# Context stacks and value tables of two attentions made in the quantised layer, first transfers in four groups, a new table of places

## The chip, the cores and the metric

The kernel runs on one core of a Trainium2 chip. The metric is the device time of one execution in microseconds; the time before is the median of three runs.

## The reference, cut to what matters

Eight batches of 128 rows x 128 features go through four layers; every layer adds a gated attention-like block and a gated feed-forward block. What the change touches are the two cross attentions whose keys and values come from the context, which never changes:

```python
# layer 2: attention a (self, masked), then b (keys and values from the context)
a = _mha(inputs, inputs, inputs, Wk1, Wv1, Wq1, Wo1, bo1, masked=True)
a = _layernorm(inputs + a, g1, b1)
c = _mha(context_seq, context_seq, a, Wk2, Wv2, Wq2, Wo2, bo2, masked=False)
...
# layer 3: attention c
q = _split_heads(query @ Wq + bq, B, S)
k = _split_heads(key @ Wk + bk, B, S)      # key = value = the context
v = _split_heads(value @ Wv + bv, B, S)
score = jnp.einsum('bhqd,bhkd->bhqk', q, k) / np.sqrt(HEAD_DIM)
weights = jax.nn.softmax(score, axis=-1)
attn = jnp.einsum('bhqk,bhkd->bhqd', weights, v)
```

There are 16 heads of 8 features. Ahead of them stand, in this order: layer 0 (an attention with input and forget gates, taken from x and the context, and a mixture of eight experts), and layer 1 (an affine layer with the mean of the context, called the mean-pooled layer below, and a feed-forward block whose activations and weights are quantised by their largest absolute value, the quantised layer). Behind attention b comes a second mixture of eight experts, behind attention c a third, small one.

## The kernel before, in words

All tensors stay in SBUF; each engine runs one list of steps in one order, and semaphores connect them. A step is a stage with an item (a batch, an expert with a half of the batches). CHAINS lists which stages follow each other, ITEMS over what each chain runs, and PLACE gives every step its place: `schedule()` sorts the steps by it, and TensorE (PE), ACT, DVE and Pool each walk through this one list and do their part of every step. So an instruction that waits holds up all later steps of its engine. WARM names steps before which TensorE runs so many matmuls that compute nothing, on a bank that the step uses anyway; they keep the engine running where it would wait. `Banks` deals out the eight PSUM banks in turn. SyncE issues all loads in the order of the list `loads` and counts them by group; `loaded(engine, group)` waits until all of a group have landed. Context, tanh of the gates and all first weights are in the groups x and x0.

The attentions a, b and c (line numbers of the profile): the products q, k, v are split into a high and a low 16-bit half and laid out side by side ("stacked") in `qs` and `ks`, each head in 32 columns; ACT writes the high halves (L1130), DVE the low ones (`low`, L1385). TensorE transposes the stacks (`a_stack`, L1006: four transposes for the queries, four for the keys), ACT copies both into `qkT` in one 128x1024 copy (L1137). Scores are computed twice: once for the row maxima (`max`, L1016 and L1020, reduced on DVE, L1753), once transposed, with the maxima subtracted (`again`, L1030; `exp`, ACT L1319); on masked a Pool clears the upper half (L660). `av` multiplies with the value table `vA`, `back` transposes and divides, `wt` and `wo` apply the output weight.

For b and c, keys and values are ready early: the stage `ctx_kv` multiplies each context block with the four weights during the quantised layer, and ACT copies the 128x512 result to `ctx_kv` (in the place of the large weight's staging). In b the stage `b_kv` then stacks it: ACT copies the keys twice and the values into `vA`, DVE subtracts for the low half. In c the same happens inside `c_kv`. `ks` and `vA` are shared by a, b and c, so this happens in turn, between the attentions.

The quantised layer is a chain with four global maxima: `f1_scale`, `f1_up`, `f1_gate`, `f1_prod`, `f1_out`. For each, DVE reduces, TensorE broadcasts the maximum (L739), DVE computes the scale, and ACT and DVE round.

At the start ACT's first instruction is the tanh of the gates (L1142), which waits for group x0. TensorE transposes the context (L765) and the gate weights (L770), then each batch's normalised rows, and multiplies both with the gate weights (L800, L802); DVE's gate arithmetic starts at L1498. The stage `w1` transposes the weight of layer 1 and prepares all biases (ACT L1154, DVE L1461 to L1467).

Of the kernel before, what the change touches and what calls it, by code (L numbers as in the profile page):

```python
# [5 lines left out]
F32 = mybir.dt.float32  # L6
# [54 lines left out]
    "ck": ["ctx_kv"],  # L61
# [6 lines left out]
    "x2": ["f1_down", "x2_z", "x2_t", "a_kv"] + ["a_" + s for s in ATT[:-2]] + ["b_kv", "a_back", "a_wt", "a_wo", "a_norm", "b_qt", "b_q"]  # L68
# [6 lines left out]
BATCHES = [(b, b, b // HALF) for b in range(NB)]  # L75
EXPERTS = [((e, g), e, g) for g in range(FPS) for e in range(NE)]
HALVES = [(g, 0, g) for g in range(FPS)]
ITEMS = {
    "n0": BATCHES, "x0": BATCHES, "x1": BATCHES, "x2": BATCHES, "x3": BATCHES, "ck": BATCHES, "f0": EXPERTS, "f2": EXPERTS,
# [28 lines left out]
    "a_stack": [278, 281, 283, 288, 292, 303, 310, 331], "a_max": [284, 290, 293, 299, 306, 316, 327, 338],  # L108
# [51 lines left out]
for _m in "abc":  # L160
    UNITS |= {_m + "_kv": [] if _m == "b" else ["qkv"], _m + "_stack": ["qk"], _m + "_max": [f"s{i}" for i in range(4)],
              _m + "_again": ["q"], _m + "_exp": [f"t{i}" for i in range(4)], _m + "_av": ["av"], _m + "_back": ["back"],
              _m + "_wt": ["t"], _m + "_wo": ["wo"]}
# [1671 lines left out]
```

## Time and profile before

| what | value |
|---|---|
| timed runs | 457.86 us median of 3 (455.61 to 459.02) |
| profiled execution | 460.25 us, of which the span from first to last instruction is 458.3 us |
| busy, share of the span | TensorE 90%, weight loads 58%, DVE 82%, ACT 70%, Pool 49% |
| instructions | 11770 |
| loads and stores | 10.56 MB on one queue, 9.3% of the 16 DMA engines' time |

A matmul's end is modelled, and matmuls overlap, so a busy TensorE is not TensorE at its peak. Shares are means over stages with different limits. Times in rows are microseconds from the span's start, unless a column says ns.

### The profile page before, as it was taken

Reading aid. Unit: us, or ns where it says so; the run is one execution under the profiler, and the core shown is the slowest. Engines: PE = TensorE matmul, PEld = TensorE weight load, DVE = VectorE, ACT = ScalarE, POOL = GpSimd, SP = SyncE. Lnnn points to the kernel's source line nnn. Section 1 sums busy time; section 2 is a strip of 40 time slices with the busy share of each in tenths; the row PEclk is TensorE's granted clock in tenths of the full one; section 3 lists DMA queues with packets and bytes.
Section 4 is the critical chain, followed back from the end, with each engine's and each line's share of the span. In section 5 each row is a group of like instructions: output and inputs, shape, how many; then the busy total and the mean of one; then the engine's idle time right before and its main releaser. Section 6 shows DMA issues by size and latency. Waiting matters only on the chain.

```text
span 458.3 us, 11770 instructions
## 1 busy us (share of the span) xinstructions
PE 410.3 (90%) x4345; PEld 264.0 (58%) x4345; DVE 374.3 (82%) x1060; ACT 322.6 (70%) x675; POOL 223.8 (49%) x322
## 2 busy tenths in 40 slices
PE   1868998899999889937999999999989999999995
PEld 1745554556657654526656777775655666767442
DVE  7447999867979988878978998999998789898633
ACT  1369878755665347874899999887468579999360
POOL 6425779935566769112456521254675755212000
PEclk9999999999999989986999999999999999999898
DMA  5870000390000000000000000000000000000001
GB/s 178 264 69 20 1 1 2 103 249 2 1 1 1 2 0 1 1 0 0 2 3 1 4 4 3 3 2 1 3 0 2 2 2 1 4 2 3 0 1 47
DMA packets 26005, 11.31 MB, mean 25 GB/s; under 512 B 16359, under 2 KB 22877, under 8 KB 25949
## 3 DMA queue, kind: packets, MB, share of 16 engines
q1 hardware_dynamic: 25948, 10.56, 9.3%
q8 instruction: 36, 0.59, 0.5%
q14 instruction: 21, 0.16, 0.1%
HBM read 10.03 MB, written 0.52 MB: 23 GB/s over the span
## 4 chain that ended last, share of the span: by engine, by line
PE 49%; DVE 27%; ACT 11%; issue 6%; POOL 3%; DMA 2%; SPq 1%; DVEq 0%; ACTq 0%
PE psum L739 15%; PE psum L925 6%; PE psum L911 3%; PE psum L910 3%; PE psum L912 3%; DVE qs L1753 3%; POOL work L679 3%; DVE stats L1360 2%; PE psum L1020 2%; DVE z L1368 2%; PE psum L1006 2%; PE psum L1110 2%; DVE at L1654 2%; PE psum L1062 2%; DVE work L1642 2%
## 5 line engine op out<-in xcount | busy, mean ns | idle before, releaser
L598 POOL TENSOR_TENSOR rstd<-mv,mhalf 128x1 f32<-128x1 f32 x88 | 48.9, 559 | 111.3 <-DVE mv L1362 110.9
L679 POOL TENSOR_TENSOR work<-work 128x512 f16<-128x512 f32 x64 | 74.6, 1190 | 34.9 <-ACT work L1198 34.9
L739 PE MATMUL psum<-maskT,identb 128*128 128x512 bf16 x226 | 65.9, 389 | 2.0 <-DVE t L1564 2.0
L1753 DVE TENSOR_REDUCE qs<-psum 128x4 f16<-128x512 f32 x96 | 59.6, 688 | 3.8 <-PE psum L1020 3.4
L1248 ACT ACTIVATE work<-psum 128x512 f32<-128x512 f32 x64 | 37.2, 594 | 27.9 <-PE psum L912 26.5
L1137 ACT ACTIVATE phase<-psum 128x1024 f16<-128x1024 f16 (+2 forms) x60 | 51.0, 878 | 7.0 <-PE psum L739 5.3
L925 PE MATMUL psum<-wout,work 128*128 128x128 f16 x768 | 48.3, 220 | 4.1 <-POOL work L679 2.6
L1198 ACT ACTIVATE work<-work 128x512 f16<-128x512 f32 x64 | 38.7, 627 | 18.7 <-DVE work L1642 12.1
L925 PEld LDWEIGHTS psum<-wout,work 128*128 128x128 f16 x768 | 45.0, 98 | 9.9 <-POOL work L679 4.8
L1319 ACT ACTIVATE phase<-psum 128x512 f32<-128x512 f32 x96 | 50.2, 632 | 0.6 <-PE psum L739 0.2
L910 PE MATMUL psum<-zTh,split 128*128 128x512 f16 x128 | 49.0, 383 | 0.3 <-POOL zTl L684 0.3
L911 PE MATMUL psum<-zTl,split 128*128 128x512 f16 x128 | 49.0, 383 | 0.0
L912 PE MATMUL psum<-zTh,split 128*128 128x512 f16 x128 | 48.9, 382 | 0.0
L1642 DVE TENSOR_TENSOR work<-work,psum 128x512 f32<-128x512 f32 x64 | 41.8, 679 | 8.1 <-PE psum L912 4.7
L1654 DVE SCALAR_TENSOR_TENSOR at<-psum,gate,at 128x128 f32<-128x128 f32 x112 | 31.2, 341 | 5.7 <-PE psum L925 5.6
L739 PEld LDWEIGHTS psum<-maskT,identb 128*128 128x128 bf16 x226 | 21.5, 102 | 18.2 <-DVE t L1564 3.1
L1137 ACT ACTIVATE zT<-psum 128x128 f32<-128x128 f32 x64 | 18.0, 291 | 19.5 <-PE psum L752 19.0
L666 POOL TENSOR_TENSOR split<-stage_f,split 128x512 f16<-128x512 f32 x16 | 18.9, 1180 | 18.6 <-ACT split L1183 18.6
L1368 DVE TENSOR_SCALAR z<-x,mv,rstd 128x128 f32<-128x128 f32 x64 | 24.8, 392 | 2.6 <-POOL rstd L598 2.5
L660 POOL TENSOR_SCALAR_AFFINE_SELECT phase<-phase 128x512 f32<-128x512 f32 x32 | 19.3, 632 | 14.2 <-ACT phase L1319 14.2
L739 PE MATMUL psum<-phase,late 128*32 128x128 f32 x768 | 26.0, 276 | 0.2
L739 PEld LDWEIGHTS psum<-phase,late 128*32 128x32 f32 x768 | 19.4, 109 | 4.2 <-ACT phase L1319 1.0
(340 smaller groups left out, 937.3 us busy)
## 6 DMA issues: line engine op xcount, KB each, us to landing
stage_f<-in_L_ffn_W_in SPq DMA_DIRECT2D x1, 2048.0 KB, 11.9
stage_f<-in_L_ffn_w SPq DMA_DIRECT2D x1, 2048.0 KB, 8.6
x<-in_x SPq DMA_DIRECT2D x1, 512.0 KB, 4.2
c<-in_ctx SPq DMA_DIRECT2D x1, 512.0 KB, 5.6
w<-in_L_ffn_W SPq DMA_DIRECT2D x2, 256.0 KB
out<-x SPq DMA_DIRECT2D x8, 64.0 KB, 1.6
phase<-in_L_ffn_w_up SPq DMA_DIRECT2D x1, 192.0 KB
phase<-in_L_ffn_w_gate SPq DMA_DIRECT2D x1, 192.0 KB
```

The lines of the kernel that those rows point to most:

```text
L598: ch.do(pool.tensor_tensor(rstd[:, col:col + 1], mv[:, col, 1:2], mhalf[:, 0:1], ALU.pow), sem("rstd_ready"))
L679: ch.do(pool.tensor_tensor(hidl[:, n % 2, k, :], act[:, n % 2, k, :], hidh[:, n % 2, k, :], ALU.subtract), sem("hid_low"))
L739: return mm_(out, a, b_, start=True, stop=True)
L910: mm_(u, winh[stage[:2]][:, e, f:f + P], xh, start=True, stop=False)
L911: mm_(u, winh[stage[:2]][:, e, f:f + P], xl, start=False, stop=False)
L912: last = mm_(u, winl[stage[:2]][:, e, f:f + P], xh, start=False, stop=True)
L925: last = mm_(u[:, j * D:(j + 1) * D], h_[:, n % 2, k, j * P:(j + 1) * P], wout16[:, w_, e, k, :], start=(k == 0 and i == 0), stop=(k == 1 ...
L1137: ch.do(A(out, view(u), ACT.Copy), banks.freed(stage, b, name))
L1319: ch.do(A(pT[:, n % 2, j, :, :], u, ACT.Exp, scale=scale), banks.freed(stage, b, f"t{j}"))
L1642: ch.do(tt(act[:, n % 2, k, :], act[:, n % 2, k, :], u, ALU.mult), free_of(stage, b, f"g{k}"))
L1654: ch.do(stt(acc[:, bb, :], ps, s, acc[:, bb, :], ALU.mult, ALU.add), fr)
L1753: ch.do(v.tensor_reduce(groups(qs[:, b, :, 3 * DA:3 * DA + 1], 4)[:, j], u, AX.X, ALU.max, negate=True), free_of(stage, b, f"s{j}"))
```

## The change

Context keys and values of both attentions are stacked, transposed and laid out ahead, during the mean-pooled and the quantised layer:

- `ctx_kv` runs over 16 items (attention b or c, batch). TensorE computes 256 columns; ACT copies the keys to one of two buffers `ctxK` and the values straight into a table of their own, `ctxV`; Pool (no longer ACT and DVE) writes the high halves and the low half into `ks`.
- The new stage `ctx_t` (16 items) transposes the four key blocks, and ACT copies 128x512 into `ctxT`, which lies where `ctx_kv` lay. Pool's stacking for c waits for b's transposes of the same batch, and a's stacking on ACT waits for c's.
- `b_kv` is gone; `b_stack` and `c_stack` transpose the queries alone and copy 128x512; `c_kv` stacks only the queries. `max`, `exp` and `av` read keys from `ctxT` and values from `ctxV`.
- Pool clears `ctxV` and sets its ones in the step `w1`.
- The first loads form four groups (x, context, gate weights, the rest of x0); the two rows of the first group norm load ahead of the large weight, in a group gn. The tanh moves from ACT's head to the fifth batch's `x0_gate`. DVE's clearing of the first attention's stacks moves from the setup into the first `x0_split`.
- The fill-in matmuls read `identb` alone, so they may run before the masks exist; there are 293 instead of 226.
- PLACE is new throughout: all eight `x0_norm` first; `w1` from place 100 to 127, `router` from 112 to 103, `scale_rows` from 231 to 252, with steps up to 685 instead of 669.

```diff
-    "ck": ["ctx_kv"],
+    "ck": ["ctx_kv", "ctx_t"],
...
+LAYERS = [((l, b), NB * l + b, 0) for l in range(2) for b in range(NB)]
...
 PLACE = {
+    "x0_norm": [1, 2, 3, 4, 5, 6, 7, 8], "x0_z": [9, 11, 12, 15, 17, 24, 26, 29],
+    "x0_t": [10, 14, 16, 18, 19, 25, 28, 31], "x0_gate": [13, 20, 21, 22, 27, 30, 32, 34],
+    "x0_split": [23, 33, 40, 41, 47, 55, 64, 70], "x0_forget": [35], "split0": [36, 71, 80, 88, 95, 101, 102, 109],
...
+    "ctx_kv": [181, 194, 204, 206, 226, 240, 241, 249, 250, 253, 255, 258, 261, 262, 266, 267],
...
+    "w8": [216, 224, 235], "ctx_t": [217, 228, 239, 256, 257, 259, 263, 264, 265, 268, 269, 271, 272, 274, 275, 276],
+    "split_out": [220, 229, 234, 254, 270, 285, 287, 295], "f1_scale": [232],
+    "f1_up": [242, 243, 245, 246, 247, 248], "f1_gate": [251], "scale_rows": [252], "f1_prod": [260],
+    "f1_out": [273], "f1_down": [277, 278, 280, 282, 284, 289, 294, 308],
...
 WARM = {
+    ("setup", 0): 2, ("x0_t", 0): 1, ("x0_gate", 0): 4, ("x0_t", 1): 3, ("x0_t", 2): 3, ("x0_t", 4): 6,
+    ("x0_t", 5): 1, ("x0_t", 7): 2, ("x0_forget", 0): 8, ("x0_stack", 0): 8, ("x0_stack", 1): 1, ("x0_score", 0): 1,
...
+        ctxT = stage_f32[:, :].bitcast(F16).rearrange("p (b l j q) -> p b l j q", b=NB, l=2, j=4)
+        ctxK = sb("ctxK", [P, 2, D])
+        ctxVw = sb("ctxV", [P, 2, NB, HA * (DA + 1) + SLOTA - DA - 1])
...
+                elif stage == "w1":
+                    ch.do(pool.memset(ctxVw[:, :, :, :], 0.0))
+                    ch.sync()
+                    ch.do(pool.memset(ctxV[:, :, :, :, DA:DA + 1], 1.0), sem("ctxV_ones"))
+                elif stage == "ctx_kv":
...
+                    pool.wait_ge(sem("ctxK_ready"), n + 1)
+                    if l == 1:
+                        banks.filled(pool, "ctx_t", (0, bb), "k")
+                    k_ = ctxK[:, n % 2, :].rearrange("p (h d) -> p h d", h=HA)
+                    hi = ks[:, bb, :, 0:4 * DA].rearrange("p h (s d) -> p h s d", d=DA)[:, :, 0:3:2, :]
+                    ch.do(pool.tensor_copy(hi, bc(k_.unsqueeze(2), [P, HA, 2, DA])))
+                    ch.sync()
+                    ch.do(pool.tensor_tensor(ks[:, bb, :, DA:2 * DA], k_, ks[:, bb, :, 0:DA], ALU.subtract), sem("ctx_stacked"))
...
 +                elif stage == "ctx_t":
+                    l, bb = b
+                    pe.wait_ge(sem("ctx_stacked"), NB * l + bb + 1)
+                    u = as16(banks.take(pe, stage, b, "k"))
+                    for j in range(4):
+                        last = tr(u[:, j * P:(j + 1) * P], ks[:, bb, 4 * j:4 * j + 4, :].rearrange("p h s -> p (h s)"), ident16[:, :])
...
-                    for i, st in enumerate((qs, ks)):
+                    for i, st in enumerate((qs, ks) if m == "a" else (qs,)):
...
 -                    loaded(act_, "x0")
-                    ch.do(A(tg[:, :], tg[:, :], ACT.Tanh), sem("tg_ready"))
...
+                elif stage == "x0_gate" and b == HALF:
+                    loaded(act_, "x0")
+                    ch.do(A(tg[:, :], tg[:, :], ACT.Tanh), sem("tg_ready"))
...
                 elif stage == "ctx_kv":
-                    copy_free(stage, b, "u", ctx_kv[:, b, :, :], lambda u: u.rearrange("p (l d) -> p l d", l=4),
-                              (sem("win_split"), NE + b + 1))
...
+                    if n >= 2:
+                        act_.wait_ge(sem("ctx_stacked"), n - 1)
+                    ch.do(A(ctxK[:, n % 2, :], u[:, 0:D], ACT.Copy), sem("ctxK_ready"))
...
+                    ch.do(A(ctxV[:, l, bb, :, 0:DA], heads(u[:, D:2 * D]), ACT.Copy), banks.freed(stage, b, "u"))
+                elif stage == "ctx_t":
+                    l, bb = b
+                    copy_free(stage, b, "k", ctxT[:, bb, l, :, :], lambda u: as16(u)[:, 0:4 * P].rearrange("p (s q) -> p s q", s=4),
+                              (sem("win_split"), NE + bb + 1))
...
-                    copy_free(stage, b, "qk", qkT[:, b, :, :], lambda u: as16(u).rearrange("p (s q) -> p s q", s=8))
+                    n = 8 if stage == "a_stack" else 4
+                    copy_free(stage, b, "qk", qkT[:, b, 0:n, :], lambda u: as16(u)[:, 0:n * P].rearrange("p (s q) -> p s q", s=n))
```

## Rows read from the trace of the kernel before

**Rows 1.** Busy time by stretches; columns: stretch, length, engines, granted clock, DMA share, GB/s.

```profile
0.00:30.80 30.80, 15.00 (x67) 12.34 (x68) 18.47 (x65) 9.72 (x27) 13.53 (x44) 1.00 0.75 186
...
87.00:155.00 68.00, 65.25 (x586) 42.01 (x585) 57.01 (x145) 35.69 (x65) 42.07 (x40) 0.97 0.22 60
155.00:171.00 16.00, 14.23 (x82) 9.18 (x81) 14.13 (x50) 7.81 (x25) 12.55 (x18) 0.93 0.01 2
171.00:214.00 43.00, 32.57 (x126) 18.20 (x125) 35.02 (x64) 30.52 (x46) 13.76 (x16) 0.87 0.00 1
214.00:300.00 86.00, 84.50 (x1401) 60.59 (x1400) 77.13 (x220) 79.77 (x187) 36.00 (x64) 1.00 0.01 3
...
385.00:421.00 36.00, 34.93 (x639) 26.16 (x642) 32.19 (x94) 35.06 (x83) 7.30 (x15) 1.00 0.01 3
```

**Rows 2.** Groups of TensorE by shape, 214 to 300 us; busy, mean ns.

```profile
L739 PE MATMUL psum<-maskT,identb 128*128 128x512 bf16 x24 | 7.9, 380 | 0.0
...
L1006 PE MATMUL psum<-ident,ks 128*128 128x128 f16 x64 | 6.2, 219 | 0.0
```

**Rows 3.** Timeline of TensorE, fill-ins: start, length, idle before.

```profile
28.05 1.46 PE L739 MATMUL psum<-maskT,identb 128*128 128x512 bf16 x3
...
182.42 1.24 PE L739 MATMUL psum<-maskT,identb 128*128 128x512 bf16 x5
```

**Rows 4.** Timeline of the start.

```profile
3.43 1.76 DVE L1434 MEMSET phase<- 128x2048 f32 x1 [0.38 <-issue]
...
7.01 1.94 PE L765 MATMUL psum<-ident,c 128*128 128x128 f32 x8 [7.01 <-DMA c<-in_ctx]
...
12.02 0.21 ACT L1142 ACTIVATE tg<-tg 128x8 f32<-128x8 f32 x1 [9.95 <-DMA wg<-in_L_ffn_Wg]
...
14.21 0.58 PE L800 MATMUL psum<-wifT,cT 128*128 128x16 f32 x2 [1.05 <-POOL wifT L730]
...
22.57 0.23 DVE L1498 TENSOR_TENSOR gi<-psum,ifb 128x64 f32<-128x64 f32 x1 [4.60 <-PE psum L802]
```

**Rows 5.** Timeline around the transposed weight of the mean-pooled layer.

```profile
74.42 1.06 ACT L1154 ACTIVATE bias<-phase 2x1024 f16<-2x1024 f32 x1
...
75.38 1.21 DVE L1461 TENSOR_REDUCE cmean<-cT 128x8 f32<-128x1024 f32 x1
...
78.70 1.68 DVE L1467 SCALAR_TENSOR_TENSOR bias<-bias,ident,phase 2x1024 f16<-2x1024 f16 x1
```

**Rows 6.** Groups of Pool by shape, the whole span.

```profile
L673 POOL TENSOR_TENSOR wout<-wout 128x256 f16<-128x256 f32 x8 | 5.2, 666 | 0.0
...
L642 POOL TENSOR_TENSOR phase<-c,phase 128x128 f16<-128x128 f32 x8 | 3.4, 429 | 5.9 <-ACT phase L1172 5.9
...
L719 POOL MEMSET late<- 128x1336 f32 x1 | 1.2, 1212 | 2.1 <-DVE c L1679 2.1
```

**Rows 7.** Groups of ACT by shape, 214 to 300 us.

```profile
L1319 ACT ACTIVATE phase<-psum 128x512 f32<-128x512 f32 x57 | 29.9, 635 | 0.5 <-PE psum L739 0.2
L1137 ACT ACTIVATE phase<-psum 128x1024 f16<-128x1024 f16 x16 | 17.2, 1077 | 0.1
L1137 ACT ACTIVATE cmeanB<-psum 128x512 f16<-128x512 f16 x16 | 10.4, 648 | 0.3 <-PE psum L1030 0.2
...
L1130 ACT ACTIVATE ks<-stage_f 128x256 f16<-128x256 f32 x8 | 3.9, 482 | 0.0
...
L1300 ACT ACTIVATE late<-stage_f 128x128 f32<-128x128 f32 x8 | 3.0, 371 | 0.0
```

**Rows 8.** Waits: who waited for whom, us, times, longest.

```profile
ACT split L1274 <- DVE q_inv L1423: 7.3, 1, 7.3
```

**Rows 9.** Busy time in one stretch of the quantised layer.

```profile
200.00:210.00 10.00, 1.11 (x4) 0.96 (x5) 8.25 (x10) 3.34 (x5) 1.15 (x1) 0.64 0.00 0
```

**Rows 10.** Groups of DVE by shape, 214 to 300 us.

```profile
L1385 DVE TENSOR_TENSOR ks<-stage_f,ks 128x128 f16<-128x128 f32 x8 | 2.2, 279 | 0.2 <-ACT late L1300 0.2
```

**Rows 11.** Groups of ACT by shape, 385 to 421 us.

```profile
L1130 ACT ACTIVATE ks<-stage_f 128x256 f16<-128x256 f32 x5 | 2.3, 468 | 0.0
```

More of the change, by code:

```diff
@@ L160 @@
 for _m in "abc":
-    UNITS |= {_m + "_kv": [] if _m == "b" else ["qkv"], _m + "_stack": ["qk"], _m + "_max": [f"s{i}" for i in range(4)],
+    UNITS |= {_m + "_kv": ["qkv"] if _m != "b" else [], _m + "_stack": ["qk"], _m + "_max": [f"s{i}" for i in range(4)],
               _m + "_again": ["q"], _m + "_exp": [f"t{i}" for i in range(4)], _m + "_av": ["av"], _m + "_back": ["back"],
@@ L528, in gated_stack @@
             ("x0", wg0[:, :], t["L0_ffn_Wg"]),
+        ] + [("gn", rows[:, i, :], t[n].partition_broadcast(P)) for i, n in enumerate(vecs) if n.startswith("L0_")] + [
             ("win", win, t["L0_ffn_W_in"].rearrange("e h f -> h e f")),
-        ] + [("rows", rows[:, i, :], t[n].partition_broadcast(P)) for i, n in enumerate(vecs)] + [
+        ] + [("rows", rows[:, i, :], t[n].partition_broadcast(P)) for i, n in enumerate(vecs) if not n.startswith("L0_")] + [
             ("wout", wout[:, :, :, :], t["L0_ffn_W_out"].rearrange("e (c p) h -> p e c h", p=P)),
@@ L647, in _ @@
                     if b == 0:
-                        loaded(pool, "rows")
+                        loaded(pool, "gn")
                         pool.wait_ge(sem("tg_ready"), 1)
@@ L754, in _ @@
             for stage, b in order:
+                if stage == "setup":
+                    pe.wait_ge(sem("ident_ready"), 1)
+                    pe.wait_ge(sem("ident16_ready"), 2)
                 for _ in range(WARM.get((stage, b), 0)):
                     u = banks.take(pe, stage, b, psum_units(stage, b)[0])
-                    one(u, identb[:, :], maskT[:, :, :].rearrange("p h q -> p (h q)"))
+                    one(u.rearrange("p (h q) -> p h q", h=4), identb[:, :], bc(identb[:, :].unsqueeze(1), [P, 4, P]))
                 if stage == "setup":
-                    pe.wait_ge(sem("ident_ready"), 1)
-                    loaded(pe, "x")
+                    loaded(pe, "c")
                     for i in range(2):
@@ L1041, in _ @@
                                 r = 32 * i
-                                last = one(us[i][:, j * P:(j + 1) * P], qkT[r:r + n, b, 4 + j, :], q2T[r:r + n, pt_turn[m, b] % 2, j, :])
+                                last = one(us[i][:, j * P:(j + 1) * P], kT[r:r + n, j, :], q2T[r:r + n, pt_turn[m, b] % 2, j, :])
                                 if j == 3:
@@ L1055, in _ @@
                             h = 4 * i + j
-                            last = one(u[32 * i:32 * i + SLOTA, j * P:(j + 1) * P], vAw[:, b, h * (DA + 1):h * (DA + 1) + SLOTA], pT[:, n % 2, j, i, :])
+                            last = one(u[32 * i:32 * i + SLOTA, j * P:(j + 1) * P], values(m, b)[:, h * (DA + 1):h * (DA + 1) + SLOTA], pT[:, n % 2, j, i, :])
                     banks.fill(last, stage, b, "av")
@@ L1283, in _ @@
                     m = stage[0]
                     if m == "a" and b == 0:
-                        act_.wait_ge(sem("stacks_filled"), 1)
                         act_.wait_ge(sem("vA_ones"), 1)
-                    if m == "b":
-                        banks.filled(act_, "a_av", b, "av")
-                    else:
-                        u = banks.get(act_, stage, b, "qkv")
+                    u = banks.get(act_, stage, b, "qkv")
                     if m == "a":
-                        k_, v_ = u[:, D:2 * D], u[:, 2 * D:3 * D]
-                    else:
-                        banks.emptied(act_, "ctx_kv", b, "u")
-                        k_, v_ = (ctx_kv[:, b, {"b": 0, "c": 2}[m] + i, :] for i in range(2))
@@ L1297, in _ @@
-                    if m != "b":
-                        twice(qs[:, b, :, 0:2 * DA].rearrange("p h (s d) -> p h s d", d=DA), heads(u[:, 0:D]))
-                    twice(ks[:, b, :, 0:4 * DA].rearrange("p h (s d) -> p h s d", d=DA)[:, :, 0:3:2, :], heads(k_))
-                    ch.do(A(vA[:, b, :, 0:DA], heads(v_), ACT.Copy), sem(m + "_kv_high"))
+                        banks.filled(act_, "ctx_t", (1, b), "k")
+                    twice(qs[:, b, :, 0:2 * DA].rearrange("p h (s d) -> p h s d", d=DA), heads(u[:, 0:D]), sem("c_kv_high") if m == "c" else None)
@@ L1301, in _ @@
+                    if m == "a":
+                        twice(ks[:, b, :, 0:4 * DA].rearrange("p h (s d) -> p h s d", d=DA)[:, :, 0:3:2, :], heads(u[:, D:2 * D]))
+                        ch.do(A(vA[:, b, :, 0:DA], heads(u[:, 2 * D:3 * D]), ACT.Copy), sem("a_kv_high"))
                 elif stage == "b_q":
```

144 lines of the change are left out of this document (85 added, 59 removed), and 67 rows, old and new, of tables (PLACE, UNITS, WARM).

## The prediction

> **What bounds the kernel now.** I read the busy time of each engine by stretches first. Cut at the points where the chain of waits changes its character, there are nine stretches, six of which matter here [rows 1]: the start up to the first attention's first copy (0 to 30.8 us), the first experts (87 to 155), the mean-pooled layer (155 to 171), the quantised layer (171 to 214), the attentions a and b (214 to 300) and the attention c (385 to 421). No single engine bounds them all. The reader is to see three kinds. In the first experts TensorE is busy 65.25 of 68 us. In the quantised layer nobody is full: ACT 30.5, Pool 13.8 of 43 us, and the granted clock falls to 0.87. In a and b, and in c, three engines are nearly full at once: ACT 79.8, DVE 77.1, TensorE 84.5 of 86 us, and ACT 35.1, DVE 32.2, TensorE 34.9 of 36 us.
>
> Is TensorE the bound in a and b? Between its real work stand 24 fill-in matmuls [rows 2] that compute nothing and only keep it running; at (1.24 - 0.38) / 4 = 0.215 us each at the full clock [rows 3] they are 5.2 us that the planner had to spare. So TensorE is not full, and ACT, then DVE, are what is short there. The Trainium skill (Trainium Kernel Development and Optimization, Performance Expectations) says the same more generally: matmul busy time is a bad measure of how full TensorE is, weight-load busy time a better one; the trace agrees, with weight loads at 60.6 of 86 us. If TensorE were the bound all the same, a and b would gain no more than the 32 transposes that leave them, 32 x 6.2 / 64 = 3.1 us [rows 2], and the sum below would be 0.9 us smaller.
>
> Then I read the timeline of the start. TensorE has the context transposed by 7.01 + 1.94 = 8.95 us, but ACT, which copies it out, stands at its first instruction, the tanh, until 12.02: its wait covers every small load of its group, and the last of these lands then. The first gate matmul comes at 14.21 and the eight batches of gates run on TensorE until 22.57, when DVE, idle for 4.60 us, gets them [rows 4]: 8.3 us, 1.04 us a batch.
>
> **The change, part by part.** The sum is made against the profiled execution, 460.25 us (span 458.3 and 1.95 around it); the median of the timed runs is 457.86, and the difference that comes out is taken off that.
>
> *Start (0 to 30.8).* The tanh and its wait leave the head of ACT's queue, x no longer waits for the context, and the gate weights have a group of their own. ACT can copy the context from 8.95 instead of 12.02 (after three small instructions), so everything behind moves by up to 3.1 us. What could be late next: DVE, which gets some of the setup's memsets between the normalisations (the longest 1.76 us [rows 4]); it has 30.8 - 18.47 = 12.3 us free in this stretch [rows 1], and their place is behind the fifth normalisation, when TensorE still has batches to do, so they cost nothing; if that cover were gone, some 2.5 us. The rows of the first norm's gain now load ahead of the large weight; that one is needed only when the first attention begins and is pushed by two small loads: nothing. TensorE: 20 more fill-ins are queued before the gates are done, behind which all gates wait. At the full level they are 20 x 0.215 = 4.3 us, at the half level (1.2 instead of 2.4 GHz), where the matmuls of 28.05 still are, 20 x (1.46 - 0.60) / 2 = 8.6 us [rows 3], although the profile gives this stretch a granted clock of 1.00. TensorE is working from 7.0 us on in both cases and would now do so without a pause; I take it that the clock rises early and the gates get shorter as the fill-ins come in. Bounds -5 and +3.3 us (see the rivals); I take -3.1.
>
> *First attention's end.* The stage that transposes the mean-pooled layer's weight moves into the first experts. Before, its bias conversion, 1.06 us on ACT at 74.42, stood on the chain of waits, just ahead of the first expert's activation [rows 5]. -1.1 us (0 to -2).
>
> *First experts.* The same stage arrives here: four DVE instructions from 75.38 to 80.38, 5.0 us [rows 5], and on Pool two new memsets for the value tables, the longer 2672 / 1336 x 1.21 = 2.4 us [rows 6]. DVE has 11 us free, Pool 26 [rows 1]. Queued behind them are DVE's product and Pool's low half of the next expert, on which TensorE's second matmuls wait; PSUM holds more than one expert's worth, so most is covered. Not covered, 3 us. I take +0.8 (0 to +3).
>
> *Mean-pooled layer.* Five of the new context steps stand here, each with a copy and a subtraction on Pool. No row shows the copy; by the nearest, a 128x256 subtraction of 0.666 and a 128x128 one of 0.429 [rows 6], a step is 1.1 us. Three output splits (0.67 each) and one large split (twice as wide, some 1.2) leave. Net some 2.3 us into 3.45 free on Pool, but this Pool also computes each norm's reciprocal root, which DVE waits for at once, and these stand behind the steps. +0.5 (0 to +2.5).
>
> *Quantised layer.* The other eleven steps: 11 x 1.1 = 12.1 us into Pool's 29.2 free us. On ACT 22 small copies and 13 of 128x512 come, 7 of 128x512 go. ACT's instructions overlap: 57 of 0.635 are busy 29.9, so one costs 0.83 of its mean [rows 7]; a small one (0.371) 0.31, a large one (0.648) 0.54. 22 x 0.31 + 6 x 0.54 = 10.1 us into 12.5 free. The tight place is the wait before the last scale, where ACT is idle for 7.3 us [rows 8]: 8 small and 7 large copies stand there, 6.3 us. TensorE is idle for most of 200 to 210, and the granted clock falls to 0.64 [rows 9]; with transposes and fill-ins there, the matmuls behind may run at the full level, perhaps 1 us. Together 0 (-1.5 to +3).
>
> *Attentions a and b.* Each batch of b loses on ACT the key stack (0.482), the value table (0.371) and half of the large copy (1.077 - 0.648): 1.28 us, eight times 10.3 us of 79.8 [rows 7]; DVE loses 8 x 0.279 = 2.2 of 77.1 [rows 10]. DVE, 74.9 us, is then the busiest. If the stretch keeps the share that its busiest engine has now (79.8 / 86 = 0.93), it takes 80.5 us, -5.5; if DVE keeps its own share of 0.897, 83.5 us, -2.5. I take -4.0. Bounds 0 and ACT's whole relief, 10.3 x 0.83 = -8.5.
>
> *Attention c.* Five key stacks of c stand in this stretch [rows 11], so ACT loses 5 x 1.28 = 6.4 of 35.1, DVE 1.4 of 32.2. In the same two ways: 30.8 / 0.974 = 31.6 us, -4.4, and 30.8 / 0.894 = 34.4, -1.6. I take -3.0 (0 to -5.3).
>
> *The rest* (first attention, second experts, tail) keeps its work; the new table only reorders it: 0.
>
> Sum: -3.1 - 1.1 + 0.8 + 0.5 + 0 - 4.0 - 3.0 = -9.9 us, so 450.3 for the profiled execution and **448.0 us** at the median.
>
> **Rivals.**
> (1) ACT's relief turns into idle time, because DVE's in-order maxima set the pace: a and b gain only DVE's 2.2, c 1.4 us. Sum -6.5, 451.4 us. For it: DVE at 0.90 in both stretches. Against it: the b stacks on ACT sit in the stretch's first half, where a's batches still run behind ACT.
> (2) The start gains nothing. TensorE stays at the half level, and the 20 fill-ins stand in the way: 8.95 + 8.6 + 8 x 1.04 = 25.9 us against 22.57, +3.3 instead of -3.1. Sum -3.5, 454.4 us. For it: the fill-ins at 28.05 still show the half level [rows 3].
> (3) Slower: a step on Pool is dear. Its copy writes sixteen heads, twice eight columns each, and no such pattern is in the trace. With a price p, the quantised layer overruns by 11p - 29.2, the mean-pooled one by 5p - 6.6 us, since the reciprocal roots and the transposes stand behind. From p = 2.85 us on the change loses all it gains; at 3.5 it is 9.3 + 10.9 = +20.2 against -9.9, 468 us. Against it: 0.43 to 0.67 us for the widths concerned.
> (4) ACT's relief counts in full: -8.5 and -5.3 in the two stretches, sum -16.7, 441 us.
>
> **How the numbers follow.** Forecast 0.50, rival 1 0.17, rival 2 0.15, rival 4 0.10, rival 3 0.08. One per cent, 4.6 us, is about what a measurement of this kernel tells from no change (its runs spread over 3.4 us). Faster by over 1%, under 453.3 us: nearly all of the forecast, most of 1, a third of 2, all of 4: 0.79. Slower by over 1%: rival 3, 0.08. Between: 0.13. The range runs from 440 to 456: it takes in rivals 1, 2 and most of 4, and leaves out 3.
>
> **What would show it.** Start right: ACT's copies of the context by 9.5 us, the gates at DVE by 19.5 to 20. First experts right: no wait of TensorE's second matmuls for Pool above 1 us. Pool right: a step of 0.9 to 1.4 us, and ACT's wait before the last scale still there, shrunk. Attentions right: a and b in 80 to 84 us with ACT below 0.87 busy, c in 31 to 34 us. The prediction is wrong if the two attention stretches keep their length, or if the quantised layer grows by more than 3 us.

## The result

The changed kernel takes 460.86 us at the median of 20 runs (457.68 to 465.09), the kernel before 457.70 (455.21 to 460.59): ratio 1.0069, 95% interval 1.0048 to 1.009. It is slower by some 0.7%; 448.0 us were forecast, with a range up to 456. The profiled execution is one of the fastest of its 20 (457.74 us, span 455.7), while that of before (460.25) took longer than 19 of the 20 times of before: the two traces laid side by side show 2.6 us won where the medians show 3.2 us lost. So below each stretch is also compared with the profiles of the experiments that leave that stretch as it was.

The page of the changed kernel, its first lines:

```profile
span 455.7 us, 11985 instructions
...
PE 416.0 (91%) x4412; PEld 265.3 (58%) x4412; DVE 380.2 (83%) x1044; ACT 318.3 (70%) x683; POOL 243.1 (53%) x356
```

Busy time by stretches, as in [rows 1]: the start, the second half of the first experts, the quantised layer, a and b with the first half of the second experts, c.

```profile
0.00:30.80 30.80, 22.30 (x146) 14.09 (x146) 18.23 (x63) 13.64 (x30) 15.28 (x46) 0.94 0.66 182
105.00:156.50 51.50, 46.09 (x416) 29.43 (x415) 47.67 (x107) 26.37 (x51) 35.95 (x34) 1.00 0.00 1
...
171.50:214.00 42.50, 40.34 (x216) 22.56 (x215) 36.83 (x66) 37.18 (x73) 28.03 (x40) 1.00 0.00 1
214.00:354.00 140.00, 133.29 (x1819) 91.18 (x1818) 126.79 (x368) 110.53 (x249) 67.08 (x107) 1.00 0.01 2
388.00:421.00 33.00, 30.77 (x553) 23.23 (x550) 28.83 (x81) 29.18 (x70) 7.09 (x14) 0.95 0.01 3
```

The reader is to see that ACT got its relief and that the stretch did not get shorter for it (140.57 us against 137.49, in the table below): from 214 to 354 us ACT is busy 0.79 of the time, and TensorE 0.95 and DVE 0.91. In 105 to 156.5 DVE is now the busier of the two.

Timeline of the start, to be read against [rows 4]:

```profile
7.92 0.60 ACT L1191 ACTIVATE cT<-psum 128x512 f32<-128x512 f32 x1 [4.77 <-PE psum L803]
...
16.16 0.20 ACT L1203 ACTIVATE tg<-tg 128x8 f32<-128x8 f32 x1
...
18.20 0.23 DVE L1559 TENSOR_TENSOR gi<-psum,ifb 128x64 f32<-128x64 f32 x1 [0.24 <-PE psum L840]
```

The context is copied from 7.92 and DVE has the gates at 18.20, 4.4 us earlier than in [rows 4]. Pool's context step, by shape, as [rows 6], and the clearing of the value table:

```profile
L749 POOL TENSOR_TENSOR ks<-ctxK,ks 128x128 f16<-128x128 f32 x16 | 7.7, 482 | 1.3
L747 POOL CAST ks<-ctxK 128x256 f16<-128x256 f32 x16 | 7.6, 474 | 7.7 <-ACT ctxK L1339 7.7
L733 POOL MEMSET ctxV<- 128x2672 f32 x1 | 2.3, 2328 | 0.0
```

A step costs 0.474 + 0.482 = 0.96 us, and ACT's wait of 7.3 us before the last scale [rows 8] is filled:

```profile
ACT split L1330 <- DVE q_inv L1483: 1.0, 1, 1.0
```

The lengths of seven stretches, each from the end of one DVE instruction to the end of the next, worked out from the traces; "other" is the profile of an experiment that has the code of before in that stretch. The first row counts from the span's start, the last ends with DVE's last instruction; behind that the span goes on for 3.9 us in before, e1 and e12 and for 3.1 us in the changed kernel, 0.8 us of gain that no row holds:

```
up to (DVE's last instruction of)      forecast  before  other       changed  changed, run e15
first product of the first experts        -4.2    81.58  79.27 e12     78.75     79.52
last sum of the first experts             +0.8    72.92  71.25 e12     77.70     77.71
f1_scale (mean-pooled layer)              +0.5    19.34  19.01 e12     17.67     18.65
f1_out (quantised layer)                   0      39.77  39.65 e12     38.98     40.64
f2_up, second half (a, b, f2)             -4.0   137.49 137.39 e1     140.57    140.60
c_wo, eighth batch (f2, c)                -3.0    81.90  81.76 e1      79.31     77.74
end                                        0      21.39  23.10 e1      19.64     22.98
```

### The profile page after: what moved, and what is told of

The parts are those of the page before. It is cut to its first block, busy times and chain, and to the rows that moved or that the text cites. A ratio compares the mean times of both kernels' runs of the same rounds, so it can differ in the third digit from the quotient of the medians.

```text
span 455.7 us, 11985 instructions
## 1 busy us (share of the span) xinstructions
PE 416.0 (91%) x4412; PEld 265.3 (58%) x4412; DVE 380.2 (83%) x1044; ACT 318.3 (70%) x683; POOL 243.1 (53%) x356
## 4 chain that ended last, share of the span: by engine, by line
PE 40%; DVE 22%; ACT 5%; issue 4%; POOL 2%; DVEq 0%; ACTq 0%
PE psum L775 16%; DVE qs L1812 2%; PE psum L963 2%; PE psum L1073 2%; DVE at L1715 2%; PE psum L782 2%; DVE work L1703 2%; PE psum L1116 2%; PE psum L1069 2%; DVE z L1428 2%; DVE stats L1420 2%; PE psum L1164 2%; POOL work L697 2%; PE psum L1056 1%; PE psum L950 1%
## 5 line engine op out<-in xcount | busy, mean ns | idle before, releaser
L697 POOL TENSOR_TENSOR work<-work 128x512 f16<-128x512 f32 x64 | 76.0, 1209 | 38.1 <-ACT work L1254 37.8
L775 PE MATMUL psum<-identb 128*128 128x512 bf16 x293 | 84.0, 389 | 5.7 <-ACT identb L1197 3.3
L1191 ACT ACTIVATE phase<-psum 128x1024 f16<-128x1024 f16 (+3 forms) x60 | 43.4, 751 | 4.1 <-PE psum L775 1.8
L775 PEld LDWEIGHTS psum<-identb 128*128 128x128 bf16 x293 | 28.0, 102 | 26.6 <-POOL ident L626 3.3
L678 POOL TENSOR_SCALAR_AFFINE_SELECT phase<-phase 128x512 f32<-128x512 f32 x32 | 19.3, 631 | 10.5 <-ACT phase L1379 10.4
L788 PE MATMUL psum<-ident,z 128*128 128x128 f32 x64 | 17.3, 288 | 5.9 <-DVE z L1428 5.2
L950 PEld LDWEIGHTS psum<-zTh,split 128*128 128x128 f16 x128 | 12.7, 99 | 15.6 <-issue 0.8
```

Of the source, the lines that this page charges most:

```text
L697: ch.do(pool.tensor_tensor(hidl[:, n % 2, k, :], act[:, n % 2, k, :], hidh[:, n % 2, k, :], ALU.subtract), sem("hid_low"))
L775: return mm_(out, a, b_, start=True, stop=True)
L950: last = mm_(u, winl[stage[:2]][:, e, f:f + P], xh, start=False, stop=True)
L1191: ch.do(A(out, view(u), ACT.Copy), banks.freed(stage, b, name))
```

## Experiments

The theory at first was that the two parts win about what was forecast and the new order of the steps gives it back (A); against it stood that the first experts swallow any lead (B), or that the context steps cost what they save (C). Times are medians; the ratio to the runs of before on the same chip stands behind each. Edits of the order are shown as lists of steps, not as the renumbered table.

**The parts one by one, in the order before (e1 to e4).** e1 is the kernel before with the start alone, e2 with the stacks alone, e3 with both; e4 is the changed kernel with one step moved:

```diff
 router 0
+w1 0
 f0_up (0, 0)
...
 f0_up (6, 0)
-w1 0
 f0_cut (6, 0)
```

> The kernel before with the new start alone: four load groups, tanh moved, clearing moved, the first 37 steps and their fill-ins as in the changed kernel; everything behind in the order before, no new context steps. Before is 457.7 us, the changed kernel 460.9. Theory A (the new order of the steps behind the start loses what the start gains: in the profile of the changed kernel DVE has the gates 4.4 us earlier, and the lead is gone at the end of the first experts): the lead of 4.4 us survives, 453 to 454 us. Theory B (the first experts swallow any lead, whatever the order): 457 to 458 us. Theory C (the context steps on Pool cost what they save): says nothing against the start, 453 to 454.

Measured 457.04 us, 0.9978 (0.9956 to 0.9999).

> The kernel before with the context stacks and value tables alone: start, fill-ins and order of all other steps as before; the context steps stand behind the same steps of the quantised layer's chain as in the changed kernel. Theory A (order loses, the stacks gain as far as ACT's and DVE's relief goes): 453 to 456 us. Theory C (Pool's stacking slows DVE and the chain of the quantised layer, and a, b and c do not get shorter because DVE sets their pace): 457.5 to 461 us.

Measured 462.77 us, 1.0119 (1.009 to 1.0148).

> Both parts, start and context stacks, but all steps behind the start in the order of the kernel before (so also the transposed weight's stage back in the first attention's end), fill-ins as before outside the start and the context steps. Theory A: both gains add up, 449 to 452 us. Theory B: as with the stacks alone, 453 to 456. Theory C: 454 to 458, the gain of the start alone or less.

Measured 465.64 us, 1.0165 (1.0125 to 1.0205).

> The changed kernel with one step moved: the stage of the transposed weight (with the clearing of the value tables on Pool) stands again ahead of the first expert's first half instead of in the middle of the first experts. If its four DVE instructions there are what loses the lead of 4.4 us between 112 and 148 us: 456 to 457.5 us. If it is the rest of the order there (the scale of the quantised weights and the normalisations ahead of the experts' products): 460 to 462, as the changed kernel's 460.9.

Measured 465.10 us, 1.0154 (1.0122 to 1.0185). Theory A falls: the start alone wins 0.2%. That is B's figure, but not B's reason: in e1 the lead is down to 0.3 us before the first experts begin (end of their first product at 79.01, in e12 at 79.27). The stacks in the old order lose more than C allowed, and so do both together; e4 missed both of its figures. The traces show why. In e2 the timeline of TensorE at the beginning of the first experts:

```profile
86.32 0.23 PE L821 MATMUL psum<-ident,router 8*128 8x8 f32 x1
90.16 2.72 PE L956 MATMUL psum<-wout,work 128*128 128x128 f16 x24 [3.61 <-issue]
92.68 0.63 PE L941 MATMUL psum<-zTh,split 128*128 128x512 f16 x1
```

and Pool's, just ahead of it:

```profile
78.60 2.32 POOL L728 MEMSET ctxV<- 128x2672 f32 x1
```

The clearing stands ahead of the weight halves and low halves on which the first down projection waits. TensorE pauses for 3.6 us and then runs at the half level (0.63 us for a matmul that takes 0.38 elsewhere). In e4 the same clearing stands beside DVE's copy of the context's mean (DVE and Pool, timeline):

```profile
78.41 0.53 DVE L1521 TENSOR_SCALAR cmean<-cmean 128x8 f32<-128x8 f32 x1
78.97 3.38 DVE L1523 COPY cmeanB<-cmean 128x1024 f32<-128x1024 f32 x1
...
79.48 2.32 POOL L730 MEMSET ctxV<- 128x2672 f32 x1
81.86 0.99 POOL L732 MEMSET ctxV<- 128x256 f32 x1
```

The copy ends 0.55 us behind the end of the clearing: 3.38 us.

**The clearing (e5 to e8).** The same four kernels (e5 from e2, e6 from e3, e7 from e4, e8 from the changed kernel) with

```diff
-                    ch.do(pool.memset(ctxVw[:, :, :, :], 0.0))
+                    ch.do(pool.memset(ctxVw[:, :, :, HA * (DA + 1):], 0.0))
```

> The stacks alone in the old order (462.8 us), with one change: Pool clears only the 368 columns of the value tables that no copy ever writes, instead of all 2672. Theory P (the clearing of 2.3 us stands ahead of the weight halves and the experts' low halves on Pool: the first down projection came after a pause of 3.6 us of TensorE instead of 1.5, and the granted clock was at its half level for 6.8 us behind it): the pause goes back to about 1.5 us and the first experts win 2 to 4 us, 459 to 461 us. Theory Q (the context steps in the quantised layer cost it all): 462 to 463.

Measured 460.06 us, 1.0058 (1.0029 to 1.0088).

> Both parts in the old order (465.6 us), with the small clearing. Theory P: 461 to 463 us. Theory Q: 465 to 466.

Measured 460.90 us, 1.0047 (1.0015 to 1.0078).

> The changed kernel with the stage of the transposed weight ahead of the first experts (465.1 us) and the small clearing. Theory P: besides Pool's 2.3 us, DVE's copy of the context's mean, 3.38 us beside the clearing instead of 0.69, gets short again; together 5 us, and DVE has nothing of this stage in the middle of the experts: 457 to 460 us. If it is the stage itself, not the clearing: 464 to 465.

Measured 463.33 us, 1.013 (1.0096 to 1.0163).

> The changed kernel (460.9 us) with the small clearing and nothing else. There the clearing runs at 105 to 108 us, Pool stands idle for 0.8 us behind it, and no DVE instruction beside it is long. Theory P and theory R (in the changed kernel the loss in the first experts is DVE's full queue, the stage of the transposed weight included, not Pool's clearing): 460 to 461 us. If the clearing costs there too: 457 to 459.

Measured 460.22 us, 1.007 (1.004 to 1.0099). P holds for e5, where the pause is back at 1.50 us, and in e6, which wins 4.7 us and ends 0.1 us below P's range. But e5 is still slower than before: its first experts take 74.0 us against 71.3 in e12, and its quantised layer 42.1 against 39.7. A fall of the clock of 3.4 us stands in each of the two in e5; in e12 the first experts have none, and the quantised layer has its fall where TensorE is busy 3.5 of 10.2 us. In the changed kernel itself the clearing costs nothing, as R had it. e7 fell outside: the copy is down to 1.47 us, but 1.8 us are won, not 5. And its first experts are as long in their second half as the changed kernel's, 50.7 us (from the seventh expert's first DVE product to the last sum) against 51.3, with 44.7 in e1, although the moved stage is no longer in there. e5, with the stacks in the old order, needs 45.0. So it is the new order, and not this stage alone, that fills DVE. What TensorE waits for in 104 to 158 us of the changed kernel goes back to DVE: TensorE waits for Pool's low halves, Pool for ACT, and ACT for DVE's products:

```profile
ACT work L1254 <- DVE work L1703: 12.1, 7, 3.7
...
PE psum L963 <- POOL work L697: 3.6, 3, 1.6
```

In e1 the two waits are 4.0 and 0.9 us in total. By shape, DVE in that stretch of e1:

```profile
L1372 DVE TENSOR_SCALAR z<-x,mv,rstd 128x128 f32<-128x128 f32 x5 | 1.7, 335 | 0.0
L1663 DVE SCALAR_TENSOR_TENSOR x<-at,tg,x 128x512 f32<-128x512 f32 x2 | 1.5, 752 | 0.1
L1480 DVE TENSOR_SCALAR w8s<-w8s 128x12 f32<-128x12 f32 x3 | 1.0, 339 | 0.1
```

and of the changed kernel:

```profile
L1428 DVE TENSOR_SCALAR z<-x,mv,rstd 128x128 f32<-128x128 f32 x6 | 3.5, 595 | 0.0
L1719 DVE SCALAR_TENSOR_TENSOR x<-at,tg,x 128x512 f32<-128x512 f32 x2 | 3.0, 1524 | 0.1
L1536 DVE TENSOR_SCALAR w8s<-w8s 128x12 f32<-128x12 f32 x3 | 1.8, 603 | 0.1
```

The same instructions last 1.8 to 2 times as long. The timeline shows what stands beside them:

```profile
132.74 1.47 DVE L1428 TENSOR_SCALAR z<-x,mv,rstd 128x128 f32<-128x128 f32 x2
132.96 2.28 POOL L697 TENSOR_TENSOR work<-work 128x512 f16<-128x512 f32 x2 [0.56 <-ACT work L1254]
134.24 1.41 DVE L1540 TENSOR_TENSOR phase<-phase,w8r 128x384 f32<-128x384 f32 x1
```

Two norms end about with Pool's first instruction, after 1.47 instead of 2 x 0.335 us. DVE's product, which reads PSUM, isn't touched: it lasts 0.69 us in the middle of the clearing. The copy of the mean, for which e4 needs 3.38 us, lasts 0.69 here, when Pool is idle:

```profile
105.35 2.33 POOL L733 MEMSET ctxV<- 128x2672 f32 x1
...
106.37 0.69 DVE L1703 TENSOR_TENSOR work<-work,psum 128x512 f32<-128x512 f32 x1 [0.58 <-PE psum L950]
...
108.43 0.69 DVE L1526 COPY cmeanB<-cmean 128x1024 f32<-128x1024 f32 x1
```

The Trainium skill (GPSIMD Engine Reference, Specifications) says that the two engines share their way to SBUF, and contend where DVE works in a two-port mode or has two SBUF inputs; the traces fit, with 3.38 us for a copy beside the clearing against 0.69 without it, and 0.69 for the product from PSUM beside it, but no row shows in which mode the copy ran.

**The order, stretch by stretch (e9, e10, e11, e13, e17).** All are built on e8, each stretch with the fill-ins of the table it comes from:

```
stretch                              e9       e10      e11      (changed: e8)
start, to x0_split 0/x0_stack 0      changed  changed  changed
first attention                      before   changed  changed
first experts, to x1_out 0           before   before   changed
to f1_out 0                          changed  changed  changed
a, b, first half of f2               before   changed  before
rest                                 changed  changed  changed
```

> Both parts with the small clearing, and the order put together from both tables, each stretch with its own fill-ins: the start as in the changed kernel, first attention and first experts as before, the mean-pooled and the quantised layer as in the changed kernel, a, b and the first half of the second experts as before, the rest as in the changed kernel. Theory R (by the profiles the new order loses 4.6 us net in the first experts with the mean-pooled layer and 3.7 in a, b and the second experts' first half, and wins in the quantised layer, c and the end): 451 to 454 us. Theory S (the time is given back in falls of the granted clock, which come wherever TensorE is held back before): 456 to 459.

Measured 457.55 us, 0.9995 (0.9974 to 1.0017): S's figure, not R's.

> The changed kernel with the small clearing (460.2 us), and only the first experts, up to the first output of the mean-pooled layer, in the order before. Theory R: 455 to 457 us. Theory S or an order that costs nothing: 459 to 461.

Measured 456.71 us, 0.9986 (0.9955 to 1.0016): R's figure, by the medians. The stretch of the first experts in e1 and in e10, to be read against 105.00:156.50 above:

```profile
105.40:150.30 44.90, 43.65 (x405) 28.38 (x404) 39.89 (x103) 24.61 (x44) 28.77 (x28) 1.00 0.00 1
```

```profile
108.80:156.00 47.20, 46.11 (x421) 30.28 (x419) 40.39 (x103) 26.64 (x51) 31.81 (x32) 1.00 0.01 1
```

DVE is back from 47.67 to 40.39 us, and TensorE is the full engine again. But e10 comes to this stretch 3.8 us later than the changed kernel (108.94 against 105.11), with the moved stage ahead of the first experts again. So at the last sum of the first experts it is only 0.5 us ahead (155.96 against 156.45), 1.7 ahead of e8's profile, and the profiled executions of e8 and e10 take the same time (457.31 and 457.36). Where the 3.5 us between their medians come from, the profiles do not show.

> The changed kernel with the small clearing (460.2 us), and only a, b and the first half of the second experts in the order before. Theory R: 456 to 457 us. Theory S or an order that costs nothing: 459 to 461.

Measured 461.36 us, 1.0094 (1.0059 to 1.0129): 0.4 us above S's figure, and far from R's. But the traces of e9 and e11 show another reason than the clock, a new pause where the pieces meet. e9's TensorE and, below it, its Pool, by time:

```profile
216.82 0.33 PE L784 MATMUL psum<-ident,z 128*128 128x128 f32 x1 [2.33 <-DVE z L1424]
```

```profile
214.56 1.29 POOL L687 TENSOR_TENSOR wout<-wout 128x256 f16<-128x256 f32 x2 [8.36 <-ACT wout L1241]
215.82 1.09 POOL L612 TENSOR_TENSOR rstd<-mv,mhalf 128x1 f32<-128x1 f32 x2
```

Two splits of the output weight stand on Pool, and on ACT behind the last scale, ahead of the first reciprocal roots; TensorE waits for the norm behind them. e13 is e9, e17 is e11, with (in e17 the fourth split goes ahead of ctx_t (1, 1) too)

```diff
 ctx_t (1, 1)
+split_out 5
 ctx_t (1, 2)
...
 ctx_t (1, 3)
+split_out 6
 ctx_t (1, 4)
 f1_out 0
...
-split_out 5
-split_out 6
 f1_down 0
```

> The order put together from both tables (457.6 us), with two steps moved: the output weight's fifth and sixth split stand ahead of the quantised layer's last scale instead of behind it, where Pool did them before the reciprocal roots of the first two norms of the next layer and TensorE paused for 2.3 us. If that pause is what took a, b and their neighbours 3 us there: 454 to 455.5 us. If the time comes back elsewhere: 457 to 458.

Measured 453.47 us, 0.992 (0.9891 to 0.9948), 0.5 us below the range, and its profile shows no wait of TensorE from 205 to 225 us: the fastest version here, 0.8% below the kernel before.

> The changed kernel with the small clearing, a, b and the first half of the second experts in the order before (461.4 us as run above), and now the output weight's fourth to sixth split a few steps earlier, ahead of the quantised layer's last scale, so that Pool has them done before the reciprocal roots. If the table's order in a and b costs 3.7 us against the order before (DVE's norms of b stand beside Pool's low halves there and last 3.1 us longer together): 456 to 457.5 us. If that order costs nothing: 459.5 to 461.

Measured 455.22 us at the median, 0.9994 (0.9956 to 1.0033) beside 456.40 of before, against e8's 1.007. That is R's side: the median is 0.8 us under R's range, while three of its twelve executions take 461 to 462 us. The stretch a, b and first half of f2 is 136.8 us long in it, 140.6 in e8: the new order, the place of the splits included, costs 3.8 us there. TensorE's waits for DVE's norms and scalings are 4.0 us in the changed kernel and 2.2 in e17. DVE's last scaling of b's norms, by shape, in the changed kernel and in e17:

```profile
L1435 DVE SCALAR_TENSOR_TENSOR t<-t,rstd,rows 128x128 f32<-128x128 f32 x8 | 5.1, 642 | 0.3
```

```profile
L1431 DVE SCALAR_TENSOR_TENSOR t<-t,rstd,rows 128x128 f32<-128x128 f32 x8 | 3.6, 451 | 0.3
```

It is the same lengthening beside Pool: in the changed kernel three of the eight stand beside a low half of 1.20 us and last 1.12 to 1.13 us, the other five stand beside nothing and last 0.35; in e17 only one stands beside a low half. Beside Pool's short reciprocal roots, in e17, they stay at 0.35. Whether that is all of the 3.8 us wasn't separated from the order.

**Which engine bounds a and b (e12, e14).** Both are the kernel before. e12 raises the fill-ins ahead of each `b_stack` by four, in WARM. e14, beside `b_stack`'s and `c_stack`'s copy cut to the queries' half, has

```diff
-                    twice(ks[:, b, :, 0:4 * DA].rearrange("p h (s d) -> p h s d", d=DA)[:, :, 0:3:2, :], heads(k_))
-                    ch.do(A(vA[:, b, :, 0:DA], heads(v_), ACT.Copy), sem(m + "_kv_high"))
+                    n_ = HA if m == "a" else 1
+                    twice(ks[:, b, 0:n_, 0:4 * DA].rearrange("p h (s d) -> p h s d", d=DA)[:, :, 0:3:2, :], heads(k_)[:, 0:n_])
+                    ch.do(A(vA[:, b, 0:n_, 0:DA], heads(v_)[:, 0:n_], ACT.Copy), sem(m + "_kv_high"))
```

> The kernel before (457.4 us) with four more fill-in matmuls ahead of each of the eight query and key transposes of b: 32 x 0.215 = 6.9 us more on TensorE, nothing on ACT and DVE. If TensorE is the bound in a and b (in the chain of waits of that stretch it is nearly alone): 462 to 464.5 us. If ACT or DVE is, as the prediction had it, they go into TensorE's free time: 457 to 459.

Measured 461.63 us, 1.009 (1.0063 to 1.0118): 0.4 us under the figure for TensorE, 2.6 above that for ACT or DVE.

> The kernel before (457.6 us) with the relief of ACT alone: in b and c it stacks the keys and writes the values of one head instead of sixteen and copies the queries' half of the stacks only, so the attention weights of b and c are not the reference's; TensorE, DVE and Pool do what they did. It takes 0.9 us of ACT's time a batch away, sixteen times. If ACT sets the pace of a, b and c, as the forecast had it: 451 to 454 us. If TensorE does: 456.5 to 458.

Measured 454.69 us, 0.9957 (0.9935 to 0.9979). Busy time of a, b and the first half of f2 in e1 (the code of before there), e12, e14 and e5:

```profile
209.00:346.40 137.40, 132.92 (x1845) 91.93 (x1844) 124.99 (x377) 115.96 (x261) 65.66 (x105) 1.00 0.01 2
```

```profile
209.20:352.50 143.30, 138.80 (x1878) 94.59 (x1877) 125.93 (x377) 116.62 (x260) 65.70 (x104) 1.00 0.01 2
```

```profile
209.20:346.30 137.10, 132.46 (x1844) 91.81 (x1844) 124.94 (x377) 111.18 (x260) 65.67 (x104) 1.00 0.01 2
```

```profile
215.20:352.00 136.80, 129.99 (x1794) 90.17 (x1814) 122.97 (x369) 110.72 (x246) 65.75 (x104) 1.00 0.01 2
```

Of 6.9 us of work added to TensorE, 5.9 lengthen the stretch; of 4.8 us of busy time taken from ACT, 0.3 come out. So TensorE sets the pace there, and ACT does not; relief of DVE alone wasn't run. e5's row misses some TensorE records (1794 where e17, with the same work, has 1812); e17's TensorE is busy 131.8 of 136.7 us. In e1, e12, e14 and e17 the stretch is TensorE's busy time and 4.5 to 4.9 us more. e14's median lies between its two figures, 2.6 us under before's; its trace has, besides the 0.3, 0.8 us less in f2's second half and c than e1's, and 1.7 less at the end, where the clock is low for 3.4 us instead of 6.8.

**The spread (e15, e16).** The changed kernel, unaltered.

> The changed kernel once more, for a profile of another execution: 457.7 to 463 us. If the spread of its runs comes from stretches of half clock at different places, an execution above 460 us shows one or two such stretches more than the one of 457.74, in a place where TensorE is full, and all else unchanged.

Measured 464.27 us, once.

> The same again: 457.7 to 463 us, as in the run before this one.

Measured 465.14 us, once. Four stretches of the first profile of the changed kernel, the seventh column being the granted clock:

```profile
20.00:24.00 4.00, 2.01 (x10) 0.91 (x9) 2.10 (x8) 2.10 (x3) 2.16 (x14) 0.98 0.76 243
150.00:156.00 6.00, 5.16 (x47) 3.73 (x48) 5.36 (x17) 1.29 (x5) 4.98 (x7) 1.00 0.01 3
200.00:206.00 6.00, 6.00 (x46) 3.59 (x44) 5.46 (x8) 5.80 (x13) 2.67 (x5) 1.00 0.01 3
432.00:440.00 8.00, 8.00 (x29) 4.24 (x29) 2.86 (x13) 4.49 (x8) 0.55 (x1) 1.00 0.00 0
```

and of e15:

```profile
20.00:24.00 4.00, 3.67 (x10) 1.52 (x10) 0.69 (x4) 3.08 (x4) 1.33 (x6) 0.59 1.02 297
150.00:156.50 6.50, 4.91 (x35) 3.76 (x36) 4.83 (x18) 1.79 (x7) 4.44 (x6) 0.74 0.00 0
200.00:206.00 6.00, 5.99 (x31) 3.58 (x32) 4.82 (x10) 5.60 (x13) 2.58 (x7) 0.72 0.01 3
432.00:440.00 8.00, 8.00 (x12) 2.90 (x12) 3.14 (x8) 0.00 (x0) 0.60 (x2) 0.57 0.00 0
```

Both times missed their range, 464.27 and 465.14 against at most 463; what was expected of the profile holds. e15 has six stretches at the half level, the first profile four. The two executions run alike to 0.1 us between these places, and in them e15 loses 2.1 us (1.3 of which the first profile loses too, right behind, by a fall of its own), 1.0, 1.7 and 3.3 us, wherever the clock is at its half level for a part. The first profile loses 1.6 us in c, where its row above shows 0.95. Together that is the difference of the spans, 5.2 us; the other 1.3 us of the 6.5 between the two times lie outside the span, and nothing here shows why. In the kernel before the longest such stretch lies in the idle part of the quantised layer [rows 9], where it costs nothing; the changed kernel has TensorE busy 6.00 of 6 us there, so a fall costs 1.7.

**The fill-ins of the context steps (e18).** e13 without the 80 of them.

> The order put together from both tables with the splits earlier (453.5 us), without the 80 fill-in matmuls that stand ahead of the context steps. If they hold the clock through the quantised layer: the profile shows a fall of the clock of some 10 us there, as in the kernel before (202.9 to 213.1 us), and with TensorE's context work inside it 454.5 to 456.5 us. If they do nothing: 452.5 to 454.

Measured 454.72 us, 0.9949 (0.9928 to 0.9969), still faster than before. The same 26 us in e13 and in e18:

```profile
189.00:215.00 26.00, 24.05 (x158) 14.76 (x157) 21.64 (x37) 22.93 (x45) 14.21 (x22) 0.93 0.00 1
```

```profile
189.00:215.00 26.00, 13.19 (x80) 10.79 (x81) 22.76 (x40) 23.83 (x47) 14.46 (x23) 0.67 0.00 1
```

They hold the clock, 0.93 against 0.67, but the layer is no shorter for it in these profiles (f1_scale to f1_out 40.7 with them, 39.0 without), and the medians, 453.47 beside 457.24 of before and 454.72 beside 456.40, hardly tell the two apart.

## Why the prediction was wrong, step by step

Two steps failed. In the two profiles they miss by 7.1 + 4.0 = 11.1 us. The other stretches, and the shorter time behind DVE's last instruction, give 3.8 us of that back, so the profiles miss the forecast by 7.3 us (-2.6 instead of -9.9). The medians miss it by 12.9, because the pair of profiles sets one of the shortest executions of the changed kernel beside one of the longest of before.

*Attentions a and b, -4.0.* The step "so TensorE is not full, and ACT, then DVE, are what is short there" is the one that failed. I took the fill-ins as time to spare; e12 shows that 32 more of them lengthen the stretch by 5.9 us, and e14 that ACT's relief alone gives 0.3. That TensorE is the bound stood there with a price of 0.9 us and had no chance among the rivals. The rule of the Trainium skill that I cited there (Trainium Kernel Development and Optimization, Performance Expectations) speaks of how close a kernel is to roofline; I took it for a sign of which engine sets the pace, and that led the wrong way: weight loads were at 0.70 of the stretch, matmuls at 0.98 [rows 1], and TensorE was the bound. The stacks in the old order win 0.6 us there (e5, 136.8 against 137.4), less than the 3.1 that I gave as the limit if TensorE were the bound. That limit was the busy time of the transposes taken alone; without them TensorE's busy time in the stretch falls by 1.2 us only (131.8 in e17, 132.9 in e1). The new order then loses 3.8 (e17). Instead of -4.0 the stretch, with the first half of the second experts, grew by 3.1. Rival 1 was right that ACT's relief would turn into idle time, but named DVE as the pace.

*First experts, +0.8 (0 to +3).* The step "DVE has 11 us free" failed, and with it "so most is covered": it took a mean over 68 us for a stretch of which the second half has TensorE at 43.65 of 44.9 us and DVE at 39.89 (e1). Measured are +4.8 against before's profile and +6.4 against one without a fall of the clock there. What came on DVE was the stage's 3.3 us, and some 4.5 more because norms and scales now stand beside Pool's instructions (47.67 - 39.89 - 3.3). That Pool lengthens them is read from the rows; no run took it away by itself. I had looked for Pool queues, not for Pool lengthening DVE. 1.3 to 1.7 us come back in the mean-pooled layer, whose norms were done earlier.

*Start, -3.1, and w1's -1.1.* The mechanism was right: copies at 7.92, gates at 18.20, fill-ins at the full level from 12.8 us on in the profiled run. The size was not: before's profiled run was itself late there. Four other profiles of the old start (e2, e5, e12, e14) have the gates at 20.1 to 20.4 us, not 22.57, so some 2 us are won in the profiled run. In most profiles with the clock low at 20 us the gates come at 19.3 to 19.8, 0.4 to 1.0 us earlier, and in e16, whose clock is low at 26 us, at 20.85, no earlier at all. The longer first attention of the new table takes more of it back: at the first product of the experts the changed kernel is 0.5 us ahead of e12. e1 measures the start at 0.2%.

*Quantised layer, 0.* Right in the new order: 38.98 us, or 40.64 where the clock falls in it, against 39.65, a step on Pool 0.96 us, ACT's wait filled. In the order before, the same steps make it 40.4 (e6) to 42.1 us (e5). Rival 3 is out. Of the clock's "perhaps 1 us" nothing is seen (e18).

*Mean-pooled layer, +0.5.* Right in the old order (e5: 19.7 against 19.0 us).

*Attention c, -3.0.* The size is right: -2.1 in the old order (e5), -2.6 and -4.2 in two profiles of the changed kernel (with f2's second half). The reason given, ACT's relief, explains at most 0.8 of it (e14); what the rest is wasn't separated.

*The rest, 0.* The end is 1.75 us shorter in the profile and 1.6 longer in e15, with the clock. Behind DVE's last instruction 0.8 us are won in every profile with the new order there, which the sum did not have.

The order itself was costed at nothing, except where a stage moved. In the first experts the changed kernel lost 6.4 us (the moved stage included), in a and b 3.8, and its good pieces (start, quantised layer, c) show only once the old order stands in the other stretches (e13). The old order does not give all of the 6.4 back: with the stacks, even with the small clearing, the first experts take 73.6 to 76.9 us in it (e5, e6, e9, e13, e18), each with a fall of the clock at 85 to 92 us. How much of that is the fall and how much Pool's added work ahead of the first down projection stays open.

## What to carry to other kernels

An engine that hardly waits in a stretch, and on which the chain runs there, is the first to be suspected as its bound, filler or not: add a known amount of filler to it and see whether the stretch grows by as much. A long step on Pool has a cost that its queue doesn't show: it can lengthen DVE's instructions on SBUF beside it (here up to 3.38 us instead of 0.69), and its place decides which. A clearing should cover only what nothing else writes. Before pricing a stage from one profile of a kernel whose runs spread by 1%, look at a second one: its start was 2.2 us slower here than in four others.

## What was not expected of the hardware

The row of before shows a granted clock of 1.00 for the start [rows 1], though the fill-ins at 28.05 run at half speed [rows 3]; the trace's record of the clock begins at 32.2 us and says nothing of that stretch. In the changed kernel six fill-ins at 12.80 us take 1.46 us, (1.46 - 0.38) / 5 = 0.216 each, the full level.

The clock also falls in the middle of b, with TensorE busy 13.65 of 14 us, in e6 (e3 has the same, at 285 us), at a cost of some 4 us:

```profile
280.00:294.00 14.00, 13.65 (x177) 9.22 (x177) 10.16 (x24) 7.61 (x18) 0.88 (x2) 0.63 0.00 1
```

e18 has a shorter one at 283 us. No profile of the changed kernel shows a fall there; why these three had one stays open.
